# A decoder layer in one kernel: feed forward tiles scheduled inside the cross attention steps, with fp32 transposes and one power for both norm roots

**Trace summary.** How to read it: one execution, slowest core, us unless ns; L and a number is a source line. 1 busy time by engine, 2 the same in 40 slices (tenths; PEclk the granted TensorE clock), 3 DMA queues, 4 the chain that set the end, 5 groups by cost and what they waited for, 6 DMA issues and landing times.

```text
span 194.6 us, 2890 instructions
## 1 busy us (share of the span) xinstructions
PE 145.5 (75%) x967; PEld 101.8 (52%) x967; DVE 122.6 (63%) x297; ACT 94.5 (49%) x266; POOL 75.3 (39%) x85
## 2 busy tenths in 40 slices
PE   6999979988989469999839999988906950057050
PEld 1447845746786357877517667556505730053040
DVE  4065455666688715899931265659599789916823
ACT  0155614847473209969694293894724044023210
POOL 6205901590126401725542082494573048102501
PEclk9999999999999979999987999999995897555855
DMA  5999999700000000000000000000000000000000
GB/s 173 381 353 312 395 274 419 219 0 7 0 0 0 7 7 0 0 3 0 0 0 0 3 2 2 0 0 3 0 0 0 0 24 24 2 3 24 0 0 24
DMA packets 5408, 12.93 MB, mean 66 GB/s; under 512 B 1661, under 2 KB 3294, under 8 KB 4750
## 3 DMA queue, kind: packets, MB, share of 16 engines
q1 hardware_dynamic: 5102, 12.19, 18.5%
q10 hardware_dynamic: 288, 0.52, 0.9%
HBM read 12.25 MB, written 0.46 MB: 65 GB/s over the span
## 4 chain that ended last, share of the span: by engine, by line
PE 47%; DVE 19%; issue 13%; ACT 10%; POOL 6%; DMA 2%; POOLq 0%; SPq 0%; ACTq 0%; DVEq 0%
PE banks L522 8%; PE banks L636 6%; PE banks L473 6%; PE banks L311 5%; PE banks L374 3%; PE banks L653 3%; PE banks L551 2%; ACT lower L882 2%; PE banks L422 2%; PE banks L574 2%; PE banks L383 2%; PE banks L634 2%; DMA lower<-in_wqk 2%; ACT w_t L721 2%; PE banks L441 2%
## 5 line engine op out<-in xcount | busy, mean ns | idle before, releaser
L1408 POOL TENSOR_TENSOR lower<-lower,xrec 112x512 f32<-112x512 f32 x16 | 17.4, 1085 | 38.6 <-DVE xrec L1245 38.6
L882 ACT ACTIVATE lower<-banks,xmax 112x128 f32<-112x128 f32 x64 | 22.6, 370 | 10.4 <-DVE xmax L1239 10.4
L688 ACT ACTIVATE lower<-banks 128x448 f32<-128x448 f32 (+2 forms) x31 | 15.1, 489 | 21.6 <-PE banks L311 10.8
L1331 POOL TENSOR_TENSOR rstd<-veps,mhalf 112x1 f32<-112x1 f32 x12 | 6.8, 566 | 44.1 <-DVE veps L940 43.7
L1239 DVE TENSOR_REDUCE xmax<-banks 112x4 f32<-112x512 f32 x16 | 11.0, 687 | 20.2 <-PE banks L636 19.8
L311 PE MATMUL banks<-identb,stage 112*128 112x112 bf16 x48 | 4.6, 261 | 24.2 <-DVE stage L1149 24.2
L636 PE MATMUL banks<-ka,big 128*112 128x128 f32 x128 | 19.7, 301 | 0.0
L636 PEld LDWEIGHTS banks<-ka,big 128*112 128x112 f32 x128 | 16.2, 190 | 3.8 <-issue 3.8
L311 PEld LDWEIGHTS banks<-identb,stage 112*128 112x128 bf16 x48 | 3.7, 121 | 26.3 <-DVE stage L1149 19.3
L311 PE MATMUL banks<-cst,lower 112*128 112x112 f32 (+1 forms) x104 | 15.1, 269 | 2.6 <-POOL lower L1408 2.6
L688 ACT ACTIVATE stage<-banks 128x448 bf16<-128x448 bf16 (+1 forms) x8 | 5.6, 729 | 23.4 <-PE banks L311 23.4
(11 more groups left out here) (153 smaller groups left out, 329.3 us busy)
## 6 DMA issues: line engine op xcount, KB each, us to landing
stage<-in_w_o SPq DMA_DIRECT2D x1, 2048.0 KB, 13.4
stage<-in_w SPq DMA_DIRECT2D x2, 1024.0 KB, 17.2
stage<-in_w_ukuv SPq DMA_DIRECT2D x2, 512.0 KB, 7.5
kv_t<-in_kv_win SPq DMA_DIRECT2D x1, 1024.0 KB, 8.2
kv_n<-in_w SPq DMA_DIRECT2D x1, 1024.0 KB, 21.0
stage<-in_w_uq SPq DMA_DIRECT2D x1, 768.0 KB, 6.3
lower<-in_x_t ACTq DMA_DIRECT2D x2, 256.0 KB, 3.5
lower<-in_wqk SPq DMA_DIRECT2D x2, 256.0 KB, 4.3
```

Source lines behind the costliest of these rows:

```text
L688: return nc.scalar.activation(dst, src, ACT.Copy, scale=scale)
L882: last = nc.scalar.activation(xprob[:, k % 3, i, :], bank[4 + k % 2][0:R, i * WIN:(i + 1) * WIN], ACT.Exp, bias=xmax[:, k % 3, i:i + 1], a ...
L1408: g.tensor_tensor(xprob[:, (k - 1) % 3, :, :], xprob[:, (k - 1) % 3, :, :], xrec[:, (k - 1) % 3, :].unsqueeze(2).broadcast_to([R, 4, WIN]) ...
```

**Starting point.**

| | us |
|---|---|
| time, median of 3 (194.65 to 197.03) | 197.02 |
| the profiled execution: its own time | 196.41 |
| the profiled execution: span | 194.6 |
| busy PE / PEld / DVE / ACT / POOL | 145.5 / 101.8 / 122.6 / 94.5 / 75.3 |

**Task.**

```python
x = layernorm(x + attn(x))                       # x: 8 x 56 x 256, causal, 16 heads of 16
x = layernorm(x + xattn(x, ctx, seg_id))         # latent attention, 16 heads, a window of keys around seg_id
x = layernorm(x + ffn(x))

def _rmsnorm(x, g):
    return g * (x * rsqrt(mean(x * x) + 1e-8))
def _act_quant(x):                               # 8 bit values by rows
    scale = 127.0 / clip(max(abs(x)), 1e-4, None)
    return clip(round(x * scale), -128, 127) / scale
def _ternary_quant(w):
    s = mean(abs(w))
    return round(tanh(w / (s + EPS))) * arctanh(s)
def _linear_bit(x, w, g):
    return _act_quant(_rmsnorm(x, g)) @ _ternary_quant(w).T
def ffn(x):                                      # 256 -> 1024 -> 256
    return _linear_bit(silu(_linear_bit(x, w1, g1)) * _linear_bit(x, w2, g2), w3, g3)
```

**Modification.**

- The steps of the feed forward stages are given anew: the stages of tile 0 and most of those of tile 1 now stand at or before step 16, where the last of the cross attention's softmax is, and the list ends after step 26 in place of 27. `context_out` stands at steps 7, 11, 15, 19 (before 8, 11, 15, 19).
- Banks: `turn_h` writes bank 6 (bank 2 for the second half of tiles 2 and 3), `down` of tile 0 writes half of bank 7, and `up` uses banks 1 and 3 except for two halves. Waits that held the feed forward's turn and down until the attention had left banks 0 and 2 move to other stages.
- Rounding: adding the constant MAGIC rounds an fp32 number. Before, VectorE added it, subtracted it again into bf16, and TensorE turned bf16. Now TensorE turns the fp32 numbers with the constant still in them, and ScalarE subtracts it while it copies the turned block to bf16 (`take`).
- The root of the second layer norm and that of the RMS norm behind it come from one POOL power of two columns; the second argument is worked out from the variance. ScalarE's square of the normed rows (L815) and three POOL operations a tile (L1366, L1371, L1373) go. VectorE subtracts the mean and multiplies by the gains in two operations of 256 columns, in `add2`, and writes the normed rows at the end of `quant_x`.
- For the last half of tile 3 VectorE multiplies the hidden rows by their gain, in place of POOL.

```diff
-            def turn_x(t):
-
-                pe.wait_ge(s_xq, t + 1)
-                if t >= 1:
-                    pe.wait_ge(s_xqt, t)
-                ob = bank[6][:, :].bitcast(BF16)
+            def turn_x(t, path):
+
+                if freed(path, ("x", t)):
+                    pe.wait_ge(s_take, freed(path, ("x", t)))
                 for g in range(2):
+                    pe.wait_ge(s_xq, 2 * t + g + 1)
                     for c in range(EC):
                         i = g * EC + c
-                        last = turn(ob[:, i * R:(i + 1) * R], xq[:, t % 2, g, c * P:(c + 1) * P], identb[0:R, 0:R])
+                        last = turn(bank[6][:, i * R:(i + 1) * R], xg[:, t % 2, g, c * P:(c + 1) * P], ident[0:R, 0:R])
                 last.then_inc(s_xqp, 1)
 
-            def up(t, hf):
+            def up(t, hf, path):
 
                 k = 2 * t + hf
                 if hf == 0:
-                    pe.wait_ge(s_xqt, t + 1)
+                    pe.wait_ge(s_take, taken(path, ("x", t)))
                 if k == 0:
+                    pe.wait_ge(s_qi, 2 * XP)
+                    pe.wait_ge(s_qn, XP)
                     pe.wait_ge(s_wrnd, 4)
-                if hf == 0 and k >= 2:
-                    pe.wait_ge(s_h, max(2, k - 1))
-                elif hf == 1 and k != 3:
-                    pe.wait_ge(s_h, max(1, k - 1))
+                else:
+                    pe.wait_ge(s_h, k if k < 5 else k - 1)
                 for g in range(2):
                     for c in range(EC):
                         last = mm(bank[up_banks(k)[g]][0:R, :], xqt[:, t % 2, g, c, :], wt[g][:, c, hf * 512:(hf + 1) * 512], start=(c == 0), stop=(c == EC - 1))
                 last.then_inc(s_uv, 1)
 
-            def turn_h(t):
-
-                pe.wait_ge(s_hq, 2 * t + 1)
-                if t >= 1:
-                    pe.wait_ge(s_hqt, t)
-                ob = bank[2][:, :].bitcast(BF16)
+            def turn_h(t, path):
+
+                for hf in range(2):
+                    if freed(path, ("h", t, hf)):
+                        pe.wait_ge(s_take, freed(path, ("h", t, hf)))
+                    pe.wait_ge(s_hq, 2 * t + hf + 1)
+                    for i in range(4):
+                        last = turn(bank[turn_bank(t, hf)][:, i * R:(i + 1) * R], hg[:, t % 2, hf, i * P:(i + 1) * P], ident[0:R, 0:R])
+                    last.then_inc(s_hqp, 1)
+
+            def down(t, path):
+
+                if t == 0:
+                    pe.wait_ge(s_wrnd, 6)
+                elif t >= 2:
+                    pe.wait_ge(s_r3, t)
                 for k in range(8):
-                    if k == 4:
-                        pe.wait_ge(s_hq, 2 * t + 2)
-                    last = turn(ob[:, k * R:(k + 1) * R], hq[:, t % 2, k * P:(k + 1) * P], identb[0:R, 0:R])
-                last.then_inc(s_hqp, 1)
-
-            def down(t):
-
-                pe.wait_ge(s_hqt, t + 1)
-                if t >= 1:
-                    pe.wait_ge(s_r3, t)
-                else:
-                    pe.wait_ge(s_wrnd, 6)
-                for k in range(8):
-                    last = mm(bank[0][0:R, 0:E], hqt[:, k, :], wt[2][:, k, :], start=(k == 0), stop=(k == 7))
+                    if k % 4 == 0:
+                        pe.wait_ge(s_take, taken(path, ("h", t, k // 4)))
+                    last = mm(down_bank(bank, t), hqt[:, k, :], wt[2][:, k, :], start=(k == 0), stop=(k == 7))
                 last.then_inc(s_y3, 1)
...
-            def square_x(t):
-                act.wait_ge(s_ln, RT + t + 1)
-                if t >= 1:
-                    act.wait_ge(s_sq, t)
-                nc.scalar.activation(junk[:, 0:E], x2[:, t, :], ACT.Square, accum_out=fs[:, t, 0:1]).then_inc(s_sq, 1)
+                nc.scalar.activation(segm[:, :], mhalf[0:1, 0:1], ACT.Exp)
+
+            def take(dst, src):
+
+                nc.scalar.activation(dst, src, ACT.Copy, bias=-MAGIC).then_inc(s_take, 1)
...
+                if n == 1:
+                    link(nc.vector.tensor_scalar(veps[:, n, t, 0:1], mv[:, n, t, 1:2], LN_EPS, None, ALU.add))
+                    nc.vector.scalar_tensor_tensor(veps[:, n, t, 1:2], veps[:, n, t, 0:1], RMS_EPS, mv[:, n, t, 1:2], ALU.mult, ALU.add).then_inc(s_var[n], 1)
+                else:
+                    nc.vector.tensor_scalar(veps[:, n, t, 0:1], mv[:, n, t, 1:2], LN_EPS, None, ALU.add).then_inc(s_var[n], 1)
...
-            def norm2(t):
-                normal(1, t, res[:, t % 2, :], x2[:, t, :], s_ln)
-
-
-            def scale_x(t):
-                f = fs[:, t, :]
-                v.wait_ge(s_gx, t + 1)
-                nc.vector.tensor_reduce(f[:, 2:4], xg[:, :, :], AXX, ALU.max, apply_absolute_value=True).then_inc(s_xg, 1)
+                if t == 0:
+                    v.wait_ge(s_g, 48)
+                if t >= 2:
+                    v.wait_ge(s_xqp, t - 1)
+                for g in range(2):
+                    gained = mark(nc.vector.scalar_tensor_tensor(xg[:, t % 2, g, :], res[:, t % 2, :], mv[:, 1, t, 0:1], g12[:, g, :], ALU.subtract, ALU.mult))
+                after(gained)
+                link(nc.vector.tensor_reduce(fs[:, t, 2:4], xg[:, t % 2, :, :], AXX, ALU.max, apply_absolute_value=True))
 
             def quant_x(t):
                 f = fs[:, t, :]
                 if t == 0:
                     v.wait_ge(s_watan, 1)
                     link(nc.vector.tensor_scalar(watan[:, :], wone[:, 0, :], 0.5, None, ALU.mult))
-                v.wait_ge(s_xg, t + 1)
-                v.wait_ge(s_rr, t + 1)
-
-                link(nc.vector.tensor_scalar(f[:, 4:6], f[:, 2:4], f[:, 1:2], 1e-4, ALU.mult, ALU.max))
-                inverse = mark(nc.vector.reciprocal(f[:, 6:8], f[:, 4:6]))
-                worth = mark(nc.vector.scalar_tensor_tensor(f[:, 10:12], f[:, 4:6], 1.0 / 127.0, watan[0:R, 0:2], ALU.mult, ALU.mult))
-                after(inverse)
-                factor = mark(nc.vector.tensor_scalar(f[:, 8:10], f[:, 6:8], f[:, 1:2], 127.0, ALU.mult, ALU.mult))
-                after(worth)
+                v.wait_ge(s_rstd[1], t + 1)
+                root = rstd[:, 1, t, 1:2]
+                link(nc.vector.tensor_scalar(f[:, 4:6], f[:, 2:4], root, 1e-4, ALU.mult, ALU.max))
+                link(nc.vector.reciprocal(f[:, 6:8], f[:, 4:6]))
+                link(nc.vector.tensor_scalar(f[:, 8:10], f[:, 6:8], root, 127.0, ALU.mult, ALU.mult))
+                for g in range(2):
+                    nc.vector.tensor_scalar(xg[:, t % 2, g, :], xg[:, t % 2, g, :], f[:, 8 + g:9 + g], MAGIC, ALU.mult, ALU.add).then_inc(s_xq, 1)
+                link(nc.vector.scalar_tensor_tensor(f[:, 10:12], f[:, 4:6], 1.0 / 127.0, watan[0:R, 0:2], ALU.mult, ALU.mult))
                 nc.vector.tensor_scalar(f[:, 14:15], f[:, 10:11], 0.5, None, ALU.mult).then_inc(s_f, 1)
-                after(factor)
-                for g in range(2):
-                    scaled = mark(nc.vector.tensor_scalar(xg[:, g, :], xg[:, g, :], f[:, 8 + g:9 + g], MAGIC, ALU.mult, ALU.add))
                 mark(nc.vector.scalar_tensor_tensor(f[:, 15:16], f[:, 10:11], 0.5, f[:, 11:12], ALU.mult, ALU.mult))
-                after(scaled)
-                if t >= 2:
-                    v.wait_ge(s_xqp, t - 1)
-                nc.vector.tensor_scalar(xq[:, t % 2, :, :], xg[:, :, :], MAGIC, None, ALU.subtract).then_inc(s_xq, 1)
+                normal(1, t, res[:, t % 2, :], x2[:, t, :], s_x2)
...
+                if k == 2 * RT - 1:
+                    v.wait_ge(s_h, k + 1)
+                    v.wait_ge(s_hqp, 2 * (t - 1))
+                    link(nc.vector.tensor_tensor(hg[:, t % 2, 1, 0:512], hraw[:, t % 2, 512:1024], g3b[:, 512:1024], ALU.mult))
...
-                h = [hg[:, t % 2, a, 0:512] for a in range(2)]
-                scaled = [mark(nc.vector.tensor_scalar(h[a], h[a], f[:, 26:27], MAGIC, ALU.mult, ALU.add)) for a in range(2)]
-                if t >= 2:
-                    v.wait_ge(s_hqp, t - 1)
                 for a in range(2):
-                    after(scaled[a])
-                    nc.vector.tensor_scalar(hq[:, t % 2, a * 512:(a + 1) * 512], h[a], MAGIC, None, ALU.subtract).then_inc(s_hq, 1)
+                    nc.vector.tensor_scalar(hg[:, t % 2, a, 0:512], hg[:, t % 2, a, 0:512], f[:, 26:27], MAGIC, ALU.mult, ALU.add).then_inc(s_hq, 1)
...
+                w = 2 if n == 1 else 1
+                g.tensor_tensor(rstd[:, n, t, 0:w], veps[:, n, t, 0:w], mhalf[:, 0:w], ALU.pow).then_inc(s_rstd[n], 1)
...
-            def gain_x(t):
-                if t == 0:
-                    g.wait_ge(s_g, 48)
-                else:
-                    g.wait_ge(s_xq, t)
-                g.wait_ge(s_ln, RT + t + 1)
-                g.tensor_tensor(xg[:, :, :], x2[:, t, :].unsqueeze(1).broadcast_to([R, 2, E]), g12[:, :, :], ALU.mult).then_inc(s_gx, 1)
-
-            def rms_x(t):
-                f = fs[:, t, :]
-                g.wait_ge(s_sq, t + 1)
```

(188 more changed lines are left out.)

23 lines of the change are left out of this document (6 added, 17 removed).

**Outcome.** The kernel now needs 5.1% more time.

The changed kernel takes 206.75 us (median of 4 runs, 205.7 to 209.0) beside 197.0 before: 1.051 times the time, with a 95% interval of 1.042 to 1.060. The profiled execution took 205.7 us, its span is 203.8 us.

The account below looks back on a forecast made before the run. TensorE bounds the kernel up to the last softmax multiply, VectorE with each tile's serial chain behind it. About 16 us gain, against about 4 of added work and 3 to 4 of stalls, nets about 8.5 less: 188.5 us, between 181.0 and 196.0.

Parts of the forecast that it names:

- about 27 us of it, and some 42 us of time: Behind the last softmax multiply: VectorE work falls from 40.15 to about 27 us, the time from 57.6 to 42 us.
- the 16 forecast: Behind the last softmax multiply: about 16 us gained by moving tile 0's rest and most of tile 1 into attention steps.
- TensorE's added work in the attention: In the attention steps: matmuls and turns of about 4 us are added and lengthen the steps in full, TensorE being busy.
- the turn that held back the last output projection: Behind the attention: a turn of tile 1 waiting for VectorE was said to delay the last output projection to 148.30 us.
- 3 to 4 us of stalls: In the attention steps: TensorE's order gains waits for VectorE and ScalarE, taken as 3 to 4 us.
- this way to the other side: Feed forward stages make TensorE wait in the attention: steps 20 us longer, tail 16 shorter, 201 us; chance of slower 0.10.
- VectorE's 18.5 busy us of 37: From 100 to 137 us VectorE works only 18.51 us, so its idle time there was to take the moved work.

**Why the prediction was wrong.**

**The main cause.** The kernel became 5% slower because the new steps put trips from TensorE to VectorE and back into two neighbouring steps of engines that work through their lists in order, in the middle of the cross attention. Projection (TensorE), sum, norm and quantising (VectorE) and turn (TensorE) stood three to four steps apart and now stand one apart. TensorE reaches the turn after 2.3 us of other work, while the turn can start only 5.9 us after the projection's end for tile 0 and 7.1 for tile 1, since VectorE has the maxima of the next step in between; so TensorE stands still, and the attention's next scores behind it. Three runs bear on it. With all new operations but the old steps, order and banks the kernel took 196.1 us, as before (ratio 0.999, 0.993 to 1.006). With only this trip made tight in that kernel, and no matmul of the feed forward's `up` or `down` moved, it took 213.0 us, and TensorE waited 17.3 us for the quantised rows where it had waited for none. And when in the changed kernel the turn read rows that were long ready, 206.75 us became 198.5. So the placing costs by itself; what share of the changed kernel's loss is this trip's, and what the other trips', the moved work's and the banks', was not isolated.

**What was right.** The prediction held that much VectorE work behind the attention would move ahead, so that about 27 us of it, and some 42 us of time, would be left behind the last softmax multiply in place of 57. The trace of the changed kernel has 26.5 us of it in 43.1 us (203.8 - 160.7): a gain of 13.8 us beside the 16 forecast. TensorE's added work in the attention was put at 4 us; by the durations at full clock it is about 5 from the scores of step 7 to those of step 15 (one more turn, its fp32 form and two hidden halves 1.9, two halves of `up` 2.1, one `down` 1.0). One reading was off: the turn that held back the last output projection in the kernel before, until 148.3 us, was the hidden turn of tile 0, not one of tile 1; the sum does not use it.

**The step that failed** is the term "3 to 4 us of stalls", with no price for the clock at all. From the scores of step 7 to those of step 15 the kernel before takes 34.1 us and the changed one 56.2. Of these 22 us, 12.0 are new waits of TensorE (8.3 for the quantised rows, 3.1 for a hidden half that frees a bank, 0.6 for a copy of ScalarE), about 5 the work, and about 5 the half clock (the lower of the two levels of the granted clock) behind the two waits for the quantised rows: the five groups of matmuls behind each took 2.7 and 2.6 us longer than the same groups at full clock, the scores among them 2.05 us against 1.13. The prediction named this way to the other side (steps longer by 20 us, tail shorter by 16, 201 us) but did not take it for the likely one. It read VectorE's 18.5 busy us of 37 as room. It was room in time, not in the order: over all steps VectorE was idle for 19.8 us ahead of the maxima because it waited for TensorE, and work that TensorE in turn waits for does not go into such a gap. The line of the maxima in the kernel before (busy, mean ns, idle before and its releaser):

```profile
L1239 DVE TENSOR_REDUCE xmax<-banks 112x4 f32<-112x512 f32 x16 | 11.0, 687 | 20.2 <-PE banks L636 19.8
```

**The clock is a part of the price.** The changed kernel with its four waits filled for the most part (0.9 to 1.5 us of each is left) by useless turns on TensorE took 200.0 us (197.4 to 203.0) in place of 206.75; the order and the waited-for rows were the same, the granted clock in the attention 0.94 in place of 0.82. The kernel with only the trip of the quantised rows made tight shows the share: of the 17 us by which it was longer than the kernel with the old steps, 9.4 were TensorE busy longer with the same matmuls, at a granted clock of 0.82 in place of 0.95 in the attention, and 8.1 TensorE standing still. The Trainium skill, page "TensorE: Matmul & The Clock Gate", section "What's actually happening", says that the slow state is the default and that activity releases it. The trace agrees: the scores' 1.13 us became 2.05 behind the wait of 3.57 us, and stayed at 1.13 when turns filled most of that wait (1.70 in place of 2.05 behind the second).

**The waits of the turns are not all of it.** When the turn of the quantised rows read rows that were long ready, the time fell to 198.5 us; when the hidden turn did so too, to 195.5, which is 1.5% below the kernel before. But most of that gain (8.2 us in the second case) lies behind the attention, where such turns skip waits that a kernel with the layer's values must keep. From the scores of step 7 to those of step 15 it was only 3.2 us (56.2 to 53.0): ScalarE's copy between the halves of a hidden turn (a wait of 3.9 us) and the bank that waits for a hidden half took over, and TensorE was busy 9 us more there than with the old steps. How the loss in the attention divides between work and waits when no trip is tight was not isolated: moving the turn one step later gave 195.6 to 204.7 us, too wide for a verdict.

**The new operations are worth nothing either way here.** fp32 turns, ScalarE's subtraction, one power for two roots and the gains on VectorE together gave 0.999 of the time. In the trace with the old steps the turns waited 25.2 us for the hidden rows, before 24.2, so the shorter chains of the late tiles do not show there; why not was not looked into.

**What to carry to other kernels.**

When work of another part is put into the steps of a pipeline whose engines each run a list in order, count for every trip to another engine and back how much the first engine has to do between sending and needing, and set that against the whole time of the trip, with what already stands ahead in the other engine's list (here 2.3 us against 5.9 and 7.1). An engine that is half idle has room only for work that nobody waits for soon. And price a wait of TensorE with the half clock behind it, not by its length alone.

**What the runs showed of the hardware that was not expected.**

Useless work made a kernel faster: 134 turns of 0.10 us each (3.48 us for 34) that nobody reads, in waits of TensorE, took 206.75 us to 200.0. The length of a wait alone did not tell what came behind it. In the changed kernel waits of 1.25 and 1.84 us (for the hidden halves) left the scores behind them at 1.13 us, and those of 3.57 and 4.77 us were followed by scores of 2.05. But in the kernel before a wait of 2.39 us was followed by scores of 2.03, and with only the trip made tight one of 3.58 us by scores of 1.67.

A VectorE operation on two columns took as long as a POOL multiply that ran beside it. In the trip of tile 0 in the changed kernel (start, length, engine, line):

```profile
110.08 1.04 POOL L1380 TENSOR_TENSOR lower<-lower,xrec 112x512 f32<-112x512 f32 x1 [1.44 <-DVE xrec L1236]
110.09 1.05 DVE L1088 TENSOR_SCALAR fs<-fs,rstd 112x2 f32<-112x2 f32 x1
```

The same line took 0.23 us in the trip of tile 1. So about 0.8 of the 5.9 us of tile 0's trip went by beside POOL's multiply. Why was not tested.
